# Scores of group 1 as fp32 products of masked queries, batch-norm statistics joined ahead, and new stage orders

## The diff under test

Group 1 is treated as group 0 was (FIRST = 2): its queries and keys are fp32 products, its queries are scaled into a cleared buffer by heads, and neither is split or moved. The clears of the key buffers and of group 1's query buffer are POOL stages; DVE cleared the second key buffer before. The hidden layer's copy has no bias any more, and the last group's statistics read PSUM. The statistics of the first 14 groups are aggregated and turned into one joined record; the final aggregation reads this record and those of the last groups, for both batch norms. The transposes of x2, the first terms of the sums and the first two ReLU groups are stages of the drain. All tables of order are new; those of the fill, the drain and the tail are cut to a sample here.

```diff
+EARLY = G - 2
+
+FIRST = 2
...
-        bn_stats1 = sb("bn_stats1", [128, HID, G, 6])
-        bn_stats2 = sb("bn_stats2", [128, G, 6])
+        bn_stats1 = sb("bn_stats1", [128, HID, EARLY * 6 + 3 + (G + 1 - EARLY) * 6])
+        bn_stats2 = sb("bn_stats2", [128, EARLY * 6 + 3 + (G - EARLY) * 6])
...
-        q_first = wide1[:, 0:HEADS * T].rearrange("p (h t) -> p h t", h=HEADS)
-        k_first = wide0[:, 0:T]
+        q_first = wide1[:, 0:FIRST * HEADS * T].rearrange("p (g h t) -> p g h t", g=FIRST, h=HEADS)
+        k_first = wide0[:, 0:FIRST * T].rearrange("p (g t) -> p g t", g=FIRST)
...
         TURN_PE = (
             ("attend", 1), ("neighbours", -3), ("aggregate", -5), ("scores", 4), ("scores", 5), ("transpose", 3),
-            ("attend", 2), ("queries", 2), ("scores", 6), ("keys", 2), ("aggregate", -4), ("attend", 3),
-            ("transpose", 4), ("mix", -5), ("scores", 7), ("aggregate", -3), ("hidden", -3), ("aggregate", -2),
-            ("transpose", 5), ("mix", -4), ("attend", 4), ("mix", -3), ("mix", -2), ("values", 2), ("transpose", 6))
+            ("queries", 2), ("attend", 2), ("keys", 2), ("scores", 6), ("aggregate", -4), ("attend", 3),
+            ("transpose", 4), ("mix", -5), ("aggregate", -3), ("scores", 7), ("hidden", -3), ("aggregate", -2),
+            ("mix", -4), ("attend", 4), ("transpose", 5), ("mix", -3), ("values", 2), ("mix", -2), ("transpose", 6))
...
         FILL_POOL = (
...
+            ("clear_keys", 0), ("split_adjacency", 0), ("clear_queries", 1), ("degree_power", 0), ("xt_high", 2),
+            ("v_third", 0), ("xt_low", 2), ("late_split", 0), ("clear_keys", 1), ("xt_high", 3), ("q_low", 2),
...
         DRAIN_PE = (
...
+            ("hidden", 15), ("hidden", 16), ("drain_clock", 0), ("mean_of_wg", 0), ("turn_x2", 0), ("turn_x2", 1), ("begin_sum", 0),
+            ("clock", 0), ("begin_sum", 2), ("begin_sum", 1), ("begin_sum", 3))
...
         DRAIN_ACT = (
...
+            ("hidden_out_1", 15), ("hidden_out_0", 16), ("x2_turned", 0), ("x2_turned", 1), ("hidden_out_1", 16),
+            ("relu", 0), ("relu", 1))
...
         DRAIN_DVE = (
...
+            ("hidden_stats_1", 13), ("agg_low", 15), ("early_sums", 0), ("early_sums", 1), ("hidden_stats_0", 14),
+            ("agg_low", 16), ("hidden_stats_0", 15), ("hidden_stats_1", 14), ("hidden_stats_1", 15),
+            ("late_weights", 0), ("hidden_stats_0", 16), ("hidden_stats_1", 16), ("hidden_sums", 0),
+            ("hidden_sums", 1), ("hidden_norm", 0), ("hidden_norm", 1))
...
+        def stats_slot(stats, index):
+
+            first = index * 6 + (3 if index >= EARLY else 0)
+            return stats[:, first:first + 6]
+
+        def early_sums_dve(dve, at, stats):
+
+            joined = stats[:, EARLY * 6:EARLY * 6 + 3]
+            dve.memset(joined[:, 0:1], float(EARLY * T))
+            dve.bn_aggr(joined[:, 1:3], stats[:, 0:EARLY * 6]).then_inc(bn_sums[at], 1)
+            dve.wait_ge(bn_sums[at], 1)
+            dve.tensor_scalar(joined[:, 2:3], joined[:, 2:3], float(EARLY * T), None, ALU.mult).then_inc(bn_sums[at], 1)
 
         def bn_sums_dve(dve, at, stats, bias):
 
-            dve.bn_aggr(bn_fin[:, at, 0:2], stats).then_inc(bn_sums[at], 1)
-            dve.wait_ge(bn_sums[at], 1)
+            dve.wait_ge(bn_sums[at], 2)
+            dve.bn_aggr(bn_fin[:, at, 0:2], stats[:, EARLY * 6:]).then_inc(bn_sums[at], 1)
+            dve.wait_ge(bn_sums[at], 3)
...
-            dve.wait_ge(h_stat, G * HID - HID + 1 + k)
-            bn_sums_dve(dve, k, bn_stats1[:, k, :, :].rearrange("p g s -> p (g s)"), zero_wide[:, 0:1])
+            dve.wait_ge(h_stat[k], len(pieces))
+            bn_sums_dve(dve, k, bn_stats1[:, k, :], bn1p[:, 0, k:k + 1])
+            dve.wait_ge(bn_mean[k], 1)
+            dve.tensor_tensor(bn_tmp[:, k:k + 1], bn_tmp[:, k:k + 1], bn1p[:, 0, k:k + 1], ALU.add).then_inc(bn_mean[k], 1)
...
-                dve.bn_stats(bn_stats2[:, ds(g, 1), :].rearrange("p a s -> p (a s)"), bank[g % BUFS_B][:]) \
-                   .then_inc(y2_stat, 1)
+                dve.bn_stats(stats_slot(bn_stats2, g), bank[g % BUFS_B][:]).then_inc(y2_stat, 1)
+                if g == EARLY:
+                    dve.wait_ge(y2_stat, EARLY)
+                    early_sums_dve(dve, MLP2, bn_stats2)
...
+        def relu_of(act, g):
+
+            need(act, mlp_mm, g + 1 - BUFS_B)
+            for k in range(HID):
+                if g < AHEAD_B:
+                    act.wait_ge(bn_ready[k], 1)
+                act.activation(hid[:, g % BUFS_B, k, :], wide[k][:, ds(g * T, T)], ACT.Relu,
+                               bias=bn_fin[:, k, 5:6], scale=bn_fin[:, k, 4:5]).then_inc(relu_done, 1)
...
-                        if group:
-                            if group == 1:
-                                sp.wait_ge(next_bufs_set, 1)
-                            else:
-                                sp.wait_ge(bufs_set, BUFS_SET)
+                        if group >= FIRST:
+                            sp.wait_ge(keys_cleared[par], 1)
...
-                    if group == 0:
+                    if group < FIRST:
                         if slot == 0:
-                            need(pe, k_hi_done, 1)
-                            need(pe, q_hi_done, 1)
-                            need(pe, q_lo_done, 1)
+                            need(pe, k_hi_done, group + 1)
+                            need(pe, q_hi_done, group + 1)
+                            need(pe, q_lo_done, group + 1)
                         need(pe, score_max, b - 1)
                         for h in range(HEADS):
-                            mm = pe.matmul((S0, S1)[b % 2][:, h * N:(h + 1) * N], q_first[:, h, slot * N:(slot + 1) * N],
-                                           k_first[:, slot * N:(slot + 1) * N], start=True, stop=True)
+                            mm = pe.matmul((S0, S1)[b % 2][:, h * N:(h + 1) * N], q_first[:, group, h, slot * N:(slot + 1) * N],
+                                           k_first[:, group, slot * N:(slot + 1) * N], start=True, stop=True)
...
-                        act.activation(wide[k][:, pc.wide_cols], src[:, pc.cols], ACT.Identity,
-                                       bias=bn1p[:, 0, k:k + 1]).then_inc(h_out, 1)
+                        if pc.group == G - 1:
+                            need(act, h_stat[k], pc.index + 1)
+                        act.copy(wide[k][:, pc.wide_cols], src[:, pc.cols]).then_inc(h_out, 1)
...
-                        if at == 0:
-                            act.wait_ge(first_set, 1)
+                        if at < FIRST:
+                            act.wait_ge(queries_cleared[at], 1)
                             for h in range(HEADS // 2):
                                 rows_of = slice(HD * h, HD * (h + 1))
-                                op = act.mul(q_first[rows_of, h, :], R0[rows_of, :], HD ** -0.5)
+                                op = act.mul(q_first[rows_of, at, h, :], R0[rows_of, :], HD ** -0.5)
                             op.then_inc(q_hi_done, 1)
...
-                def hidden_stats(group, halves=range(HID)):
+                def hidden_stats(pc, halves=range(HID)):
 
                     for k in halves:
-                        need(dve, h_out, group * HID + k + 1 if group < G - 1 else LAST_B * HID + k + 1)
-                        dve.bn_stats(bn_stats1[:, k, ds(group, 1), :].rearrange("p a s -> p (a s)"),
-                                     wide[k][:, ds(group * T, T)]).then_inc(h_stat, 1)
+                        if pc.group < G - 1:
+                            need(dve, h_out, pc.index * HID + k + 1)
+                            src = wide[k][:, pc.wide_cols]
+                        else:
+
+                            need(dve, h_mm, pc.index * HID + k + 1)
+                            src = h_banks(pc)[k][:, pc.cols]
+                        dve.bn_stats(stats_slot(bn_stats1[:, k, :], pc.index), src).then_inc(h_stat[k], 1)
+
+                def early_sums(k):
+
+                    need(dve, h_stat[k], EARLY)
+                    early_sums_dve(dve, k, bn_stats1[:, k, :])
...
+                    elif stage == "clear_queries":
+                        pool.memset(q_first[:, at].rearrange("p h t -> p (h t)"), 0.0).then_inc(queries_cleared[at], 1)
+                    elif stage == "clear_keys":
+                        pool.memset(k_head[:, at].rearrange("p a h b n -> p (a h b n)").bitcast(F32), 0.0) \
+                            .then_inc(keys_cleared[at], 1)
```

More of the change, by code:

```diff
@@ L267, in build, with split_count @@
         P, L, H = -1, 1, 3
+        def split_count(group):
+            return group - FIRST + 1
         q_mm, k_mm, v_mm = sem("q_mm"), sem("k_mm"), sem("v_mm")
@@ L281, in build @@
         nm0, nm1, sh1 = sem("nm0"), sem("nm1"), sem("sh1")
-        g_mm, h_mm, h_out, h_stat = sem("g_mm"), sem("h_mm"), sem("h_out"), sem("h_stat")
+        g_mm, h_mm, h_out = sem("g_mm"), sem("h_mm"), sem("h_out")
+        h_stat = [sem(f"h_stat{k}") for k in range(HID)]
```

(116 more changed lines are left out.)

226 lines of the change are left out of this document (123 added, 103 removed), and 86 rows, old and new, of tables (DRAIN_ACT, DRAIN_DVE, DRAIN_POOL, FILL_POOL).

## The computation

```python
x = _layernorm(x + attention(x, W, adj))           # 4 heads, softmax masked by adj
x = _layernorm(x + modulated_graph(x, W[3], adj, bias))   # diag, upper and lower part of adj
x = _layernorm(x + gcn_mlp(x, adj))                # A_hat x, then W1, batchnorm, relu, W2, batchnorm
x = _layernorm(x + graph_lstm(x, adj))             # two graph layers, then LSTMs over windows of 1 to 4 nodes

def _batchnorm(x, gamma, beta):                    # over all 64 * 128 rows
    mu = jnp.mean(x, axis=0)
    var = jnp.var(x, axis=0)
    return (x - mu) * jax.lax.rsqrt(var + EPS) * gamma + beta
# in gcn_mlp
h = jax.nn.relu(_batchnorm(x @ W1.T + b1, g1, be1))
out = _batchnorm(h @ W2.T + b2, g2, be2)
```

## Baseline

| what | us |
|---|---|
| time, median of 3 runs (range) | 365.52 (364.31 to 367.92) |
| span of the profiled execution, slowest core | 362.6 (cores: 361.1 to 362.6) |
| busy in that span: PE / DVE / ACT / POOL | 345.6 / 294.4 / 304.3 / 232.3 |
| first score product of group 0 begins | 9.88 |
| POOL's first operation on q of group 1 begins | 15.60 |
| last hidden product ends; first ReLU of the second layer begins | 267.40; 270.82 |
| second layer's 64 products | 271.75 to 299.44 |
| aggregation of the second batch norm | 0.60 |
| PE idle in 10 to 20, 20 to 30, 30 to 40 and 40 to 50 us | 0, 0.78, 2.19, 0.50 |

### One profiled run, no edit

One profiled execution on the slowest core, in us unless ns is written; L12 is line 12 of the kernel. 1 busy time (PEld: TensorE's weight loads), 2 busy tenths in 40 slices (PEclk: granted clock), 3 DMA queues, 4 the chain that ended last, 5 costly groups with the idle time before them and its releaser, 6 DMA issues. The chain is left out here.

```text
span 362.6 us, 9487 instructions; the slowest of 8 cores (361.1 to 362.6 us)
## 1 busy us (share of the span) xinstructions
PE 345.6 (95%) x2813; PEld 291.6 (80%) x2813; DVE 294.4 (81%) x1417; ACT 304.3 (84%) x762; POOL 232.3 (64%) x368
## 2 busy tenths in 40 slices
PE   8998899999999999999999999999999998999994
PEld 3765698898998998989999899888764447679994
DVE  6779899899999998999999999987675436447766
ACT  2778799899999999999999999996779955578774
POOL 7347898988889787898888987789610003700232
PEclk9999999999999999999999999999999999999997
DMA  3369665353563634637436354300007000000001
GB/s 94 80 159 219 186 166 136 79 127 89 118 157 100 155 88 118 156 87 167 108 99 163 96 125 103 73 2 4 1 2 231 0 0 2 0 3 1 0 2 58
DMA packets 19300, 32.22 MB, mean 89 GB/s; under 512 B 4017, under 2 KB 5426, under 8 KB 19122
## 3 DMA queue, kind: packets, MB, share of 16 engines
q1 hardware_dynamic: 19106, 31.43, 35.2%
q10 hardware_dynamic: 144, 0.20, 0.2%
HBM read 11.43 MB, written 0.52 MB: 33 GB/s over the span
## 5 line engine op out<-in xcount | busy, mean ns | idle before, releaser
L1484 ACT ACTIVATE work_a<-work_a 128x128 f32<-128x128 f32 x256 | 82.2, 409 | 0.9 <-DVE work_a L1649 0.8
L1649 DVE CUSTOM_DVE_ANT_0 work_a<-bank,mask 128x128 f32<-128x128 f32 x256 | 58.9, 286 | 0.6 <-issue 0.4
L1258 PE MATMUL bank<-w_l,work_a 128*128 128x128 f32 x384 | 52.2, 279 | 0.7 <-ACT work_a L1445 0.7
L1258 PEld LDWEIGHTS bank<-w_l,work_a 128*128 128x128 f32 x384 | 47.1, 191 | 1.1 <-ACT work_a L1445 0.8
L1571 DVE SCALAR_TENSOR_TENSOR probs_lo<-bank,probs_hi 128x512 f16<-128x512 f32 x64 | 43.6, 682 | 0.5 <-ACT probs_hi L1439 0.4
L1439 ACT ACTIVATE probs_hi<-bank 128x512 f16<-128x512 f32 x64 | 38.7, 605 | 2.9 <-PE bank L1267 2.8
L1267 PE MATMUL bank<-ident,work_a 128*128 128x128 f32 x256 | 39.1, 275 | 1.5 <-DVE probs_lo L1571 1.5
L1343 PE MATMUL bank<-k_head,q_pairs 128*128 128x256 f32 x240 | 38.1, 290 | 2.0 <-issue 1.8
L1343 PEld LDWEIGHTS bank<-k_head,q_pairs 128*128 128x128 f32 x240 | 32.8, 189 | 4.1 <-issue 2.6
L1445 ACT COPY work_a<-bank 128x384 f32<-128x384 f32 x64 | 31.2, 488 | 5.8 <-PE bank L1231 3.1
L1750 POOL TENSOR_TENSOR work_a<-work_a,neg_half_wide 128x4 f32<-128x4 f32 (+1 forms) x34 | 33.2, 977 | 2.7
(11 more groups left out here) (204 smaller groups left out, 1015.6 us busy)
## 6 DMA issues: line engine op xcount, KB each, us to landing
q_pairs<-q_parts SPq DMA_DIRECT2D x60, 128.0 KB, 2.3
k_head<-k_parts SPq DMA_DIRECT2D x60, 128.0 KB, 2.4
work_a<-in_xt SPq DMA_DIRECT2D x16, 256.0 KB, 3.8
work_a<-in_x SPq DMA_DIRECT2D x16, 256.0 KB, 4.0
k_head<-k_parts SPq DMA_DIRECT2D x60, 64.0 KB, 2.0
lstm_w<-in_lstm_w SPq DMA_DIRECT2D x1, 2048.0 KB, 10.3
out<-fin SPq DMA_DIRECT2D x2, 192.0 KB, 2.1
wqkv<-in_wqkv ACTq DMA_DIRECT2D x1, 192.0 KB, 3.6
```

The lines of the kernel that those rows point to most:

```text
L1258: mm = pe.matmul(z_bank(y)[:, b * D:(b + 1) * D], agg3[:, b % 2, k * N:(k + 1) * N], w_l1[:, k, :], start=(k == 0), stop=(k == 2))
L1484: e = act.activation(scores[:, b % 2, cols], scores[:, b % 2, cols], ACT.Exp, bias=neg_max[:, b % 2, h:h + 1], scale=-1.0)
L1649: op = dve.tensor_tensor_reduce(scores[:, b % 2, cols], (S0, S1)[b % 2][:, cols], mask[:], -1.0, 3.0e38, ALU.add, ALU.min, neg_max[:, b % ...
```

## Measured

New time over old: 0.9646, so faster.

The changed kernel takes 353.41 us (median of 4 runs) against 366.44 us, a ratio of 0.9646 (95% interval 0.9596 to 0.9696): 3.5% faster, outside the predicted range on the fast side. One of the changed kernel's four runs was in a slower state (403.38 us, granted clock 0.81 to 0.84 on four cores); it counts in the median and not in the ratio. In the profiled executions the slowest core's span went from 362.6 to 351.9 us, at a granted clock of 1.00 in both up to the last 10 us. The two medians lie 13.0 us apart, the two spans 10.7 us; it is the spans that can be laid out by stage. The changed kernel's profiled run took 353.65 us from outside, 1.7 us more than its span; by the same 1.7 us the profiled execution of the kernel before took 364.3 us (an estimate), about its fastest run (364.31), and so most of the remaining 2.3 us lies between executions of the kernel before.

What follows compares the result with a forecast made beforehand. Until the drain PE was taken to set the pace, busy 139.05 of 140 us from 90 to 230 us. The terms gave 365.5 - 2.0 - 0.8 - 0.35 - 0.7 = 361.7 us, range 357.8 to 366.2.

Steps and rivals of the forecast that it cites:

- A new order in the loop: Loop, 90 to 230 us: PE busy 139.05 of 140 us, so reordering without removing operations returns very little.
- Fill: 2.0 us: Fill: without group 1's moves those of group 2 start earlier, taking 2.0 of PE's 3.0 us idle.
- The rival in the prediction: Fill and loop: POOL's clears delay group 2 by 3 us, plus loop waits; ends at 368.5 us; no separate chance given.
- its other half: Loop: the new order adds a wait of 0.2 us in each of the nine turns.
- First batch norm: 0.8 us: First batch norm: statistics' side about 1.4 us shorter, but ACT's added copies wait for PE; 0.8 us counted.
- Second batch norm: 0.35 us: Second batch norm: final aggregation shrinks by 0.35 us, and the one ahead fits into DVE's idle time.
- Orders of drain and tail: 0.7 us: Drain and tail: their new orders together gain 0.7 us.

## Review

### Why the prediction was wrong

The direction was right and the size was not: 361.7 us (357.8 to 366.2) was forecast, 353.4 us was measured, 3.5% under the kernel before where 1.0% was expected. The main cause of the outcome is the new order of stages in fill and loop, on engines that take their stages in order: with group 1's lighter treatment in the fill it brings 7.8 of the 10.7 us between the two profiled spans (362.6 and 351.9 us), 4.5 in the fill and 3.3 in the loop. Against the forecast, the loop gave 3.3 us more, the fill 2.5 more, drain and tail 1.8 more and the first batch norm 0.8 less.

**"A new order in the loop can return very little there, since no operation in it is removed."** This step failed; it also rested on PE being busy for 139.05 of 140 us. The turn went from 15.03 to 14.66 us, 3.3 us in all, and the new loop order alone, put into the kernel before, took 363.07 us against 365.71 (ratio 0.9919, 0.9894 to 0.9944) with a turn of 14.65, so that neither the new fill nor the changed operations are needed for it. The 0.37 us of a turn are two things. Five of the eight turns of the kernel before took 14.85 to 14.92 us and three took 15.15, 15.16 and 15.56; over all eight cores its turns took 14.80 to 15.80 us and those of the changed kernel 14.62 to 14.79. So some 0.2 us come at every turn and the rest comes from the turns that took longer; what those waited for was not followed up. PE's busy time is a poor measure of room, because a product's row reaches past the start of the next one: six mix products are recorded as 0.83 us but hold the next block back by 0.59 or 0.67, so a delay below some 0.2 us per block is covered. What it costs was to be read from start to start. The Trainium skill (Perfetto Trace Analysis, section Identifying the Most-Contended Engine) states that the share in which matmuls are busy is not a good measure of how close TensorE is to its roofline, because pipelined instructions look smaller in the trace, and names the share of peak FLOP/s and the busy share of weight loads as the measures. This trace agrees that the busy share misleads, but here the rows look longer than what they cost, not smaller: over eight turns the matmuls were busy for 99% (119.34 of 120.22 us) and the weight loads for 92% (110.76), and in the changed kernel 100% and 94% (117.31 and 110.03 of 117.31).

**Fill: 2.0 us, because group 1's moves and splits go away.** Measured 4.5 us, and the reason given was half of it. In the old orders the treatment alone brought nothing (365.26 us, ratio 0.9998). Undone in the new orders it cost 5.4 us (358.85), and the old order of the fill with the treatment kept cost 5.9 us (359.33). Neither half pays alone. The chain is that of group 2's first moves: rounding on POOL, query products, moves, scores.

| kernel (starts in us) | rounding of group 2 | its first moves | its first scores | values of group 6 |
|---|---|---|---|---|
| before | 18.60 | 25.96 | 37.38 | 90.72 |
| treatment alone, old orders | 18.31 | 24.92 | 36.89 | 91.19 |
| changed, old fill order | 18.79 | 25.41 | 37.35 | 92.68 |
| changed, group 1 as before | 18.41 | 28.62 | 41.59 | 91.51 |
| changed | 14.53 | 22.28 | 34.86 | 86.24 |

The prediction took it that without group 1's moves those of group 2 start earlier. With the treatment alone they started 1.0 us earlier, and nothing of it was left at group 6: POOL stood 6.74 us before a stage that needed ACT, and the rounding behind that stage came only 0.3 us sooner. The new order puts that rounding ahead of the waiting stage, and the large clear behind it. The rival in the prediction, clears on POOL that delay group 2 by 3 us, did not happen for the same reason: the second clear begins at 19.96, after group 2's split. Nor did its other half, a wait of 0.2 us more in each turn of the loop: the turn fell by 0.37. In the experiment with the old order of the fill one clear also went back to DVE, so the 5.9 us are of both.

**First batch norm: 0.8 us, from a statistics' side 1.4 us shorter.** Measured 0.0, and this step failed twice. From the last hidden product's end to the first ReLU it was 3.42 us before and 3.35 after, 0.07 us shorter and not 1.4: the aggregation of 21 numbers takes 0.23 us where that of 96 took 0.57, but it starts 0.2 us later, because the new order of DVE puts a subtraction, which waits 0.41 us for a product of PE, ahead of the last statistics. And PE's own queue of 4.3 us between the last hidden product and the second layer is full in both kernels; 1.5 us of it are the seven products of keep_clock, whose results nothing reads (0.44 and 1.08 us from start to start). The first ReLU's result and the end of that queue come within 0.1 us of each other in both, so by these rows a gain would need both shortened. That was not tried.

**Second batch norm: 0.35 us.** Right: 0.59 us with 96 numbers, 0.22 with 15, and the early aggregation (0.53 us) lies in DVE's idle time.

**Orders of drain and tail: 0.7 us.** Measured 0.8 us in the drain and 2.1 - 0.37 = 1.7 us in the tail by the traces. With the tail's old order alone put back, the changed kernel took 354.26 us, 0.9 us more, and its tail 61.9 to 62.2 us by core where the changed kernel has 60.3 to 60.7; so the order of the tail is worth some 1.6 us. The drain's part was not tried by itself; with the new loop order in front of it the old drain took 42.85 us, where it had taken 41.40 behind the old loop and the new drain takes 40.61 behind the new one.

The range was too narrow because its low end assumed that nothing could come from the stretch that makes up a third and more of the time.

### What to carry to other kernels

In a kernel of in-order engines, dropping work from an engine that is idle part of the time moves nothing unless the stage that is wanted sooner is also taken out from behind the one that waits; ask for each dropped operation which stage starts earlier, and on what it waits next. A matmul engine that is shown busy for 99% can still have 2.5% of room; compare starts to starts over one turn of the loop, block by block, before an order is said to be worthless. Tables of order belong together: putting the old loop order into the changed kernel cost 7 us, 2.8 of it in the first and the last turn, where the new loop order in the kernel before had brought 3.

### What the runs showed of the hardware

The time from the start of a block of products on PE to the start of the next depends on which kinds stand beside it. Rows of PE's timeline, kernel before and then the changed kernel:

```profile
129.27 0.83 PE L1258 MATMUL bank<-w_l,work_a 128*128 128x128 f32 x6
129.86 0.72 PE L1343 MATMUL bank<-k_head,q_pairs 128*128 128x256 f32 x4
130.41 0.34 PE L1231 MATMUL bank<-adj_hi,x_hi 128*128 128x384 f32 x1
...
132.91 0.60 PE L1267 MATMUL bank<-ident,work_a 128*128 128x128 f32 x4
133.35 0.83 PE L1258 MATMUL bank<-w_l,work_a 128*128 128x128 f32 x6
134.02 0.19 PE L1281 MATMUL bank<-v_parts,probs_hi 128*128 128x68 bf16 x1
```

```profile
120.39 0.60 PE L1307 MATMUL bank<-ident,work_a 128*128 128x128 f32 x4
120.75 0.47 PE L1269 MATMUL bank<-xt_hi,wqk_hi 128*128 128x512 f32 x1
...
122.66 0.64 PE L1385 MATMUL bank<-k_head,q_pairs 128*128 128x256 f32 x4
123.14 0.34 PE L1269 MATMUL bank<-adj_hi,x_hi 128*128 128x384 f32 x1
```

Six mix products hold PE for 0.59 us when score products of split data follow (129.86 - 129.27) and for 0.67 us when an attend follows (134.02 - 133.35); four transposes for 0.44 us ahead of a mix (133.35 - 132.91) and 0.36 us ahead of a split product (120.75 - 120.39). The 0.67 us ahead of an attend are the same in all eight turns of both kernels, and the 0.59 in all eight of the kernel before. But what a block saves can turn up in the next one: ahead of the same product (adj_hi by x_hi), four score products take 0.55 us behind a mix (130.41 - 129.86) and 0.48 us behind a split product (123.14 - 122.66). So a single block's time is no price of an order; the sum over a turn is. Averaged over eight turns, mix blocks went from 2.69 to 2.60 us a turn, transposes from 1.85 to 1.73 and scores from 2.01 to 1.90, while the first product of each query and key block (xt_hi by wqk_hi) went up from 0.55 to 0.63; the whole turn got 0.37 us shorter. How much of this is a cost of changing the kind of product and how much a short semaphore wait was not isolated, and neither was which of the loop's four tables matters most.
